# GpSimd instead of VectorE makes the two packed subtractions in the split of C

## The edit

The helper that makes the two subtractions moves from VectorE's program to GpSimd's, and its semaphore gets another name. VectorE made them in a step's third tile, after its scans of units 5 and 10 and its product with C of units 4 and 9. GpSimd makes them behind its products with B of units 6 and 10 of the same tile. Ahead of a pair's first step GpSimd makes them after its part of the first softplus and the product u. ScalarE's waits stand where they were.

```diff
--- before.py
+++ after.py
@@ -236,7 +236,7 @@
         u_ready = sem("u_ready")
         low_ready = sem("low_ready")
         split_act = sem("split_act")
-        split_dve = sem("split_dve")
+        split_rest = sem("split_rest")
 
         c_loaded = sem("c_loaded")
         mean_ready = sem("mean_ready")
@@ -500,6 +500,12 @@
                     pool.tensor_tensor(pprod[:, j, :], hb[:, (t * N + i) % HSLOTS, :], c_sb[:, j, :],
                                        ALU.mult).then_inc(pprod_ready, 1)
 
+                def split_pool(part, step):
+
+                    pool.wait_ge(split_act, step * 2 + (part + 1))
+                    pool.tensor_tensor(split[:, 2, :] if part else c_pk, c_pk, split[:, part, :],
+                                       ALU.subtract).then_inc(split_rest, 1)
+
                 def step_body(k, c, nxt):
                     step = p * STEPS + k * NT + c
                     for t in range(TILES):
@@ -510,6 +516,8 @@
                             direct(g, t, i)
                             if i in POOL_AT[t]:
                                 times_c(step, g, t, POOL_AT[t].index(i))
+                            if nxt and t == 2 and i in (6, 10):
+                                split_pool((6, 10).index(i), step + 1)
                             if t < TILES - 1 or nxt:
                                 if i in (11, 12, 13):
                                     softplus_pool(i - 11, (t + 1) % TILES, g + 1)
@@ -519,6 +527,8 @@
                 for part in range(3):
                     softplus_pool(part, 0, p * STEPS * TILES)
                 scaled(0, 0, 0, p * STEPS * TILES)
+                for part in range(2):
+                    split_pool(part, p * STEPS)
                 for k in range(K):
                     with pool.Fori(0, NT - 1) as c:
                         step_body(k, c, (k, c + 1))
@@ -614,12 +624,12 @@
                     if part == 0:
                         act.wait_ge(c_packed, step * 16 + 16)
                     else:
-                        act.wait_ge(split_dve, step * 2 + 1)
+                        act.wait_ge(split_rest, step * 2 + 1)
                     act.activation(split[:, part, :], c_pk, ACT.Copy).then_inc(split_act, 1)
 
                 def store_split(step):
 
-                    act.wait_ge(split_dve, step * 2 + 2)
+                    act.wait_ge(split_rest, step * 2 + 2)
                     apart(act)
                     act.dma_start(c3_dram.rearrange("r p x -> p r x"), split).then_inc(c3_stored, 16)
 
@@ -873,12 +883,6 @@
                 end_phase(dve, p, 0)
 
 
-                def split_dve_part(part, step):
-
-                    dve.wait_ge(split_act, step * 2 + (part + 1))
-                    dve.tensor_tensor(split[:, 2, :] if part else c_pk, c_pk, split[:, part, :],
-                                      ALU.subtract).then_inc(split_dve, 1)
-
                 def scan(g, t, i):
 
                     n, here = g * N + i, hb[:, (t * N + i) % HSLOTS, :]
@@ -933,12 +937,8 @@
                                 times_c(step if after else step + 1, after, 0)
                             if i == 1 and t > 0:
                                 add_y(k, c, t - 1, step)
-                            if nxt and t == 2 and i in (4, 9):
-                                split_dve_part((4, 9).index(i), step + 1)
                     add_y(k, c, TILES - 1, step)
 
-                for part in range(2):
-                    split_dve_part(part, p * STEPS)
                 dve.memset(carry[:], 0.0).then_inc(carry_cleared, 1)
                 dve.wait_ge(carry_cleared, p + 1)
                 for i in range(2):
```

## The computation

```python
def ss2d(x, ...):                              # D_=192 channels, N_=16 states, K_=4 directions, L=3136
    ...                                        # projection, 3x3 depthwise convolution, silu
    xs = jnp.stack([x0, x1, x0[..., ::-1], x1[..., ::-1]], axis=1)
    xdbl = jnp.einsum('bkdl,kcd->bkcl', xs, x_proj_w)
    dts, Bs, Cs = jnp.split(xdbl, [R_, R_ + N_], axis=2)
    dts = softplus(einsum('bkrl,kdr->bkdl', dts, dt_proj_w) + dt_proj_b)
    A = -jnp.exp(A_logs).reshape(K_, D_, N_)
    def step(h, inp):
        xt, dtt, Bt, Ct = inp
        h = h * jnp.exp(dtt[..., None] * A) + (dtt * xt)[..., None] * Bt[:, :, None, :]
        return (h, jnp.einsum('bkdn,bkn->bkd', h, Ct))
    ...
```

## The kernel as it stood

| | before |
|---|---|
| median of 3 runs | 11017.66 us |
| lowest to highest | 10971.89 to 11080.72 us |
| the profiled execution | 11050.73 us |
| its span | 11048.9 us |
| VectorE busy | 9378.5 us (85%) |
| GpSimd busy | 8134.8 us (74%) |
| TensorE matmuls busy | 7952.9 us (72%) |
| ScalarE busy | 4888.5 us (44%) |

### One profiled run, no edit

How to read it: one execution, slowest core, us unless ns; L and a number is a source line. 1 busy time by engine, 2 the same in 40 slices (tenths; PEclk the granted TensorE clock), 3 DMA queues, 4 the chain that set the end, 5 groups by cost and what they waited for, 6 DMA issues and landing times.

```text
span 11048.9 us, 131888 instructions
## 1 busy us (share of the span) xinstructions
PE 7952.9 (72%) x26172; PEld 4114.8 (37%) x26172; DVE 9378.5 (85%) x8182; ACT 4888.5 (44%) x8334; POOL 8134.8 (74%) x4532
## 2 busy tenths in 40 slices
PE   5777777766577777776667777777656677777766
PEld 2333333334333333334433333333443333333344
DVE  6999999964699999995579999999457999999954
ACT  2444544442345445444234445454323444454442
POOL 3999999931399999992148999999114989999921
PEclk9999999986699999998679999999868989999986
DMA  3555565530255566552025555555203555655510
GB/s 90 170 169 173 179 179 181 174 86 4 68 179 179 175 183 181 175 177 64 8 88 169 176 178 183 181 179 174 50 9 96 169 158 176 185 179 179 174 52 9
DMA packets 662880, 1536.35 MB, mean 139 GB/s; under 512 B 182663, under 2 KB 198344, under 8 KB 661396
## 3 DMA queue, kind: packets, MB, share of 16 engines
q1 hardware_dynamic: 615156, 1491.85, 44.9%
q10 hardware_dynamic: 47104, 38.55, 1.3%
HBM read 1488.33 MB, written 41.75 MB: 138 GB/s over the span
## 4 chain that ended last, share of the span: by engine, by line
PE 35%; issue 25%; DVE 25%; POOL 7%; DMA 2%; ACT 2%; DVEq 1%; SPq 1%; POOLq 1%; ACTq 0%
PE ps L1196 16%; DVE arena L887 10%; DVE arena L899 7%; PE ps L1188 5%; POOL arena L491 4%; PE ps L1293 4%; PE ps L1169 3%; DMA arena<-bc_scratch 2%; PE ps L1322 2%; DVE xconv L872 2%; DVE yscan L918 1%; POOL arena L500 1%; PE ps L1285 1%; POOL arena L457 1%; PE ps L1139 1%
## 5 line engine op out<-in xcount | busy, mean ns | idle before, releaser
L491 POOL TENSOR_TENSOR arena<-arena 128x784 f32<-128x784 f32 x3072 | 5626.5, 1858 | 126.0 <-DMA arena<-bc_scratch 105.8
L887 DVE TENSOR_TENSOR_SCAN arena<-ps,carry,arena 128x784 f32<-128x784 f32 x3072 | 5625.7, 1842 | 67.0 <-issue 34.5
L1196 PE MATMUL ps<-arena,ident 128*128 128x392 f32 x12288 | 4747.7, 517 | 0.0
L637 ACT ACTIVATE ps<-arena,negA 128x784 f32<-128x784 f32 x3072 | 2814.5, 916 | 3976.7 <-DVE arena L887 3573.4
L1196 PEld LDWEIGHTS ps<-arena,ident 128*128 128x128 f32 x12288 | 2403.7, 200 | 1325.1 <-issue 227.1
L1188 PE MATMUL ps<-arena,sel 96*128 (+1 forms) x5120 | 1374.0, 352 | 1857.0 <-DVE arena L899 1572.7
L899 DVE TENSOR_TENSOR arena<-arena,ps 128x784 f32<-128x784 f32 x2560 | 2426.2, 948 | 244.4 <-PE ps L1188 229.3
L457 POOL TENSOR_TENSOR arena<-arena,neg_half 112x4 f32<-112x4 f32 (+1 forms) x176 | 204.7, 1179 | 1905.5 <-DVE arena L1002 1719.3
L1188 PEld LDWEIGHTS ps<-arena,sel 96*128 96x128 bf16 x5120 | 375.2, 100 | 3302.5 <-DVE arena L899 2560.6
L500 POOL TENSOR_TENSOR arena<-arena 128x784 f32<-128x784 f32 x512 | 949.3, 1854 | 343.8 <-PE ps L1196 186.2
L479 POOL TENSOR_TENSOR arena<-arena 128x784 f32<-128x784 f32 x192 | 355.0, 1849 | 517.4 <-ACT arena L593 517.4
(11 more groups left out here) (141 smaller groups left out, 6287.0 us busy)
## 6 DMA issues: line engine op xcount, KB each, us to landing
arena<-bc_scratch SPq DMA_DIRECT2D x2432, 392.0 KB
arena<-bc_scratch SPq DMA_DIRECT2D x2304, 196.0 KB
bc_scratch<-arena ACTq DMA_DIRECT2D x64, 196.0 KB, 3.5
xconv<-in_x SPq DMA_DIRECT2D x8, 1176.0 KB, 13.2
xn_scratch<-arena SPq DMA_DIRECT2D x4, 2352.0 KB, 10.6
c_scratch<-arena ACTq DMA_DIRECT2D x64, 147.0 KB, 4.2
arena<-c_scratch ACTq DMA_DIRECT2D x64, 147.0 KB, 3.9
arena<-xn_scratch SPq DMA_DIRECT2D x4, 2352.0 KB, 13.8
```

The lines of the kernel that those rows point to most:

```text
L491: pool.tensor_tensor(hb[:, (t * N + i) % HSLOTS, :], u[:, t, :], b_sb[:, j, :], ALU.mult).then_inc(dbx_ready, 1)
L637: act.activation(dA[i % 2], dt[:, t, :], ACT.Exp, scale=negA[:, k * UPS + t * N + i:k * UPS + t * N + i + 1]).then_inc(dA_ready, 1)
L887: dve.tensor_tensor_scan(here, dA[i % 2], here, carry[:, t * N + i:t * N + i + 1], ALU.mult, ALU.add).then_inc(h_ready, 1)
L1196: mm = pe.matmul(ps[:, y_bank + h, 0:RCH], ident[:], buf[:, h * RCH:(h + 1) * RCH], start=False, stop=False, skip_group_check=True)
```

## On the chip

The edit saved 1.3% of the run time.

| | before | after |
|---|---|---|
| median | 11021.15 us (4 runs, 10971.89 to 11080.72) | 10877.46 us (4 runs, 10869.65 to 10883.07) |
| ratio after/before | | 0.9867, 95% interval 0.9818 to 0.9916 |
| profiled execution | 11050.73 us | 10876.68 us |

The kernel became 1.3% faster, and its executions lie within 13 us of each other instead of 109 us.

A forecast was written before the change was run, and what follows sets the result against it. The prediction took VectorE and GpSimd to share the scan stage's limit, with GpSimd the fuller after the change. From 11018 us it took 84 us of per-step gain and 80 us of long holds: 10854, predicted as 10855 us, range 10780 to 10970.

The forecast's parts named there:

- Which engines share the limit: Scan stage: VectorE and GpSimd share the limit, busy 1447.77 and 1433.75 us of 1500 us.
- VectorE is freed of 2.67 us a step, and GpSimd as the fuller engine gives back about half: Scan steps: VectorE loses two subtractions, GpSimd gains about 1.0 us and becomes fuller, VectorE waits about 1.2 us.
- The irregular term: Scan stage: single subtractions held up long beside GpSimd's work block the scan and go, 98 us seen, 80 us booked.
- The way to the other side: GpSimd takes 2.5 us or more per subtraction, kernel ends near 11150 us; chance of slower by over 1% 0.05.
- the ordinary gain: Scan steps: 1.4 us saved a step, over 60 steps 84 us.

## Afterwards

### Why the prediction was nearly right: a small subtraction that had to wait for GpSimd

The change took 144 us off the median. The main cause is that both operands of the two subtractions lay in SBUF and VectorE therefore waited for GpSimd's operation, mostly for the rest of one, now and then for nine or ten in a row, with the scan standing behind it. In the kernel before, 123 of the 128 subtractions ended 0.22 to 0.23 us after an operation of GpSimd, and the other five took less than 0.4 us. With one operand read from PSUM instead (another row of C, so the values of the split are not the right ones there), VectorE's subtractions in the scan steps took 0.332 us each, against 3.02 us on average for the second and 1.19 us for the first in the kernel before, and the kernel took 10836 us, less than the changed one's 10877 us. With the subtractions at the same place of VectorE's order but both operands in SBUF it took 11414 us, on a chip where the kernel before took 11093.

The Trainium skill ("SBUF — State Buffer", section "SBUF: two separate sides") says that a VectorE operation with two SBUF inputs and a GpSimd operation that reads SBUF take turns on a shared pair of ports, each for a whole instruction. For the ordinary holds the trace agrees: a subtraction of 1.53 us ended after GpSimd's running operation, and GpSimd's next one was longer (1.95 us instead of 1.83). In the long holds the measurement differs: VectorE waited already, and GpSimd's next instruction still went ahead of it, nine times in a row in the one of 18.06 us.

Point by point:

- Which engines share the limit: right. VectorE was busy 97% and GpSimd 96% of the scan stretch before; afterwards GpSimd was busy 97% and VectorE 95%.
- VectorE is freed of 2.67 us a step, and GpSimd as the fuller engine gives back about half: the mechanism was right, the size a little too good. Booked were 1.4 us a step, 84 us; the ordinary steps shrank by 1.16 us, 70 us. The price on GpSimd was taken by proportion, 0.46 us for 196 columns, and is 0.56 us. The wait of VectorE for GpSimd was put at 1.2 us a step and is 1.6. With GpSimd's subtractions made twice, 72 us of added work made the kernel 63 us longer, so each tenth of a microsecond there counts nearly in full. A step was taken as 125 us and is 129.62, which changes the idle times per step by 0.2 us and the booked gain not at all.
- The irregular term: that a few subtractions were held very long, that they stood in the scan's way and that they would go, was right. Six holds cost 99 us in the profiled execution (16.6 us each, all of it lost, where some was expected to be made up by GpSimd's lead). But the profiled execution of before was 30 us slower than the median one, and the number of long holds is what varies: with four of them the same kernel took 11012 us. The median gain of 144 us leaves 74 us for this term as a remainder, four or five holds; in the executions without a profile they were not counted. Booking 80 us was near that by luck: each hold was priced too low, and the six of the one profiled execution were taken for those of the median.
- The way to the other side, a subtraction of 2.5 us or more on GpSimd: it did not come. The longest on GpSimd was 0.60 us.
- Sum: 10855 us forecast, 10877 measured. The term that missed is the ordinary gain, 14 us too large; another 6 us lie in the long-hold term, and the median of before came out 3 us above the one that the sum starts from.

What stays open is why the second subtraction is held long and the first never is (none in 64 in each of four traces with both operands in SBUF: the kernel before twice, the one with only the second moved, and the one with the new order). They differ in result type, in the row of GpSimd work beside them and in where they begin within a GpSimd operation. In the kernel before, 116 of the 120 second ones of the scan steps (two traces) began 0.5 to 0.6 us into one, in short holds as in long ones, and the first ones anywhere from 0.0 to 1.8 us; with one operand in PSUM the second ones are spread too, from 0.05 to 1.75 us. Nine of the first ones in the four traces began where the long ones do, 0.51 to 0.57 us, and none was long, which are too few to rule that reason out. None of the three was varied alone. That the place in VectorE's order matters is shown: directly behind a scan instead of a product, 31 of the 60 second ones were long.

### What to carry to other kernels

Look at the longest instruction of a group and not only at its mean: a VectorE operation here that took more than fifty times its own work beside a GpSimd that ran without a gap was waiting, and the profile counted it as busy. The small operations with two SBUF operands cost VectorE about four to nine times their work while GpSimd was full (1.19 and 3.02 us against 0.33); try such ones on GpSimd, or better, with one operand read from PSUM where that is free. When a kernel's executions spread by a per cent and another's do not, look for such holds in the trace, and in more than one, before the forecast takes its price from one execution.

### What the runs showed of the hardware

- An operation of VectorE can lose its turn to GpSimd again and again: 17.67 us for 0.33 us of work, until GpSimd itself ran dry. All 41 holds of over 10 us in three traces ended that way, 0.22 to 0.23 us after GpSimd's last operation. The Trainium skill ("SBUF — State Buffer", "SBUF: two separate sides") describes the lock as going to whichever starts first, and here the one that had waited did not get it.
- How often that happens differed with the place in VectorE's order: ten times in 120 second subtractions of the kernel before (two traces) behind a product that reads PSUM, 31 times in 60 directly behind a scan, on another chip.
- GpSimd took 0.56 us for the subtraction of 128x196 and VectorE 0.33 us with a PSUM operand. The Trainium skill ("GPSIMD Engine Reference", "4.1 Engine selection") puts two-input operations at about twice VectorE's time; here it is 1.7 times.
